# Layer 1's rows of a four-layer graph network: split into fp16 parts first, and turned by transposing DMA transfers

**Profiler page.** How to read it: one execution, slowest core, us unless ns; L and a number is a source line. 1 busy time by engine, 2 the same in 40 slices (tenths; PEclk the granted TensorE clock), 3 DMA queues, 4 the chain that set the end, 5 groups by cost and what they waited for, 6 DMA issues and landing times.

```text
span 1605.6 us, 37728 instructions
## 1 busy us (share of the span) xinstructions
PE 1459.8 (91%) x10451; PEld 947.2 (59%) x10451; DVE 1322.7 (82%) x5036; ACT 1039.6 (65%) x3417; POOL 1064.5 (66%) x1548
## 2 busy tenths in 40 slices
PE   3799999999999999999999999999999999998753
PEld 2456666565665666566566656666566656665431
DVE  3367989898988889888998989898898988988742
ACT  3166677677676767767676767677676777777632
POOL 1377777677776767777676768767676776776510
PEclk6699999999999999999999999999999999999865
DMA  3000000000000000000000000000000000000000
GB/s 90 13 14 28 2 28 27 28 27 27 26 27 1 26 27 27 27 26 27 0 27 27 27 27 27 27 27 2 26 27 27 27 27 26 13 15 14 1 27 13
DMA packets 37671, 37.27 MB, mean 23 GB/s; under 512 B 2352, under 2 KB 37424, under 8 KB 37552
## 3 DMA queue, kind: packets, MB, share of 16 engines
q1 hardware_dynamic: 37552, 36.12, 6.8%
HBM read 19.34 MB, written 16.78 MB: 22 GB/s over the span
## 4 chain that ended last, share of the span: by engine, by line
PE 69%; DVE 12%; issue 6%; ACT 6%; DVEq 1%; POOL 0%; ACTq 0%; POOLq 0%
PE R L434 27%; PE S L510 11%; PE O L434 5%; PE PT L519 5%; PE R L427 4%; PE PV L532 4%; PE R L577 4%; PE R L570 4%; DVE e_masked L1015 4%; PE R L476 3%; DVE e_leaky L1007 2%; PE R L471 2%; ACT e_sum L730 2%; ACT probs L708 2%; DVE t_low L899 1%
## 5 line engine op out<-in xcount | busy, mean ns | idle before, releaser
L708 ACT ACTIVATE probs<-scores,negmax 128x128 f32<-128x128 f32 x1024 | 395.4, 391 | 3.2 <-DVE negmax L963 3.2
L963 DVE CUSTOM_DVE_ANT_0 scores<-S,mask 128x128 f32<-128x128 f32 x1024 | 235.5, 285 | 79.6 <-PE S L510 74.0
L1288 POOL TENSOR_TENSOR probs<-probs,rsums 128x512 f32<-128x512 f32 x256 | 265.0, 1040 | 38.1 <-DVE rsums L973 37.6
L510 PE MATMUL S<-k_wide,qT 128*128 128x512 f32 x512 | 270.1, 609 | 3.7 <-DVE negmax L963 3.7
L1281 POOL TENSOR_SCALAR k_wide<-kT,head_rows 128x512 f32<-128x512 f32 x256 | 205.3, 818 | 68.0 <-DVE kT L946 67.5
L1217 POOL TENSOR_SCALAR xhat<-x,negmean,rstd 128x256 f32<-128x256 f32 x384 | 218.1, 579 | 21.2 <-POOL rstd L1208 21.2
L708 ACT ACTIVATION_READ_ACCUMULATOR probs<-scores,negmax 128x1 f32 x1024 | 195.6, 191 | 0.0
L872 DVE BATCH_NORM_STATS2 stats<-x 128x6 f32<-128x256 f32 x512 | 185.8, 415 | 8.7 <-DMA x<-in_x 4.2
L663 ACT ACTIVATE hT_high<-R 128x512 f16<-128x512 f32 x192 | 114.1, 594 | 104.3 <-PE R L427 103.1
L1264 POOL TENSOR_TENSOR relsq<-relT 128x512 f32<-128x512 f32 x32 | 33.3, 1040 | 213.3 <-DVE relT L906 213.3
L519 PEld LDWEIGHTS PT<-ident,probs 128*128 128x128 f32 x1024 | 123.8, 141 | 54.4 <-issue 34.2
(11 more groups left out here) (174 smaller groups left out, 4083.5 us busy)
## 6 DMA issues: line engine op xcount, KB each, us to landing
x<-in_x SPq DMA_DIRECT2D x32, 512.0 KB, 3.4
out<-x SPq DMA_DIRECT2D x32, 512.0 KB, 3.3
k_wide<-in_L_gnn_Wq SPq DMA_DIRECT2D x2, 256.0 KB, 4.3
k_wide<-in_L_gnn_Wk SPq DMA_DIRECT2D x2, 256.0 KB, 4.6
k_wide<-in_L_gnn_Wv SPq DMA_DIRECT2D x2, 256.0 KB, 4.9
k_wide<-in_L_gnn_Wo SPq DMA_DIRECT2D x1, 256.0 KB, 5.3
k_wide<-in_L_gnn_W SPq DMA_DIRECT2D x1, 256.0 KB, 3.9
k_wide<-in_L_gnn_a SPq DMA_DIRECT2D x1, 256.0 KB, 4.2
```

The costliest lines, as they stand in the source:

```text
L510: last = mm(S.tensor[:], qT[g.parity][:, m, b * N:(b + 1) * N], k_wide[g.parity][:, m, b, :, :].rearrange("p h n -> p (h n)"), start=True, ...
L708: last = activation(probs[:, u % 4, h, :], scores1[:, u % 2, h, :], ACT.Exp, scale=-1.0, bias=negmax[:, u, h:h + 1], accum_out=sums[:, u, ...
L963: last = v.tensor_tensor_reduce(scores1[:, u % 2, h, :], S.tensor[:, h * N:(h + 1) * N], mask1[:], -1.0, BIG, ALU.add, ALU.min, negmax[:, ...
L1288: p.tensor_tensor(probs[:, u % 4, :, :], probs[:, u % 4, :, :], rsums[:, u, :].unsqueeze(2).to_broadcast([P, HQ, N]), ALU.mult)\
```

**Starting point.**

- time, median of 3 runs: 1610.67 us (1610.09 to 1613.4)
- span of the profiled execution: 1605.6 us
- mean granted TensorE clock: 0.952
- PE busy: 1459.8 us (91%), 10451 matmuls
- DVE busy: 1322.7 us (82%)
- POOL busy: 1064.5 us (66%)
- ACT busy: 1039.6 us (65%)
- chain that ended last, by engine: PE 69%, DVE 12%, issue 6%, ACT 6%

**Computes.**

```python
h = jnp.maximum(_layernorm(x, axis=-1), 0.0)
x = x + _L1_gnn_ref(h, adj, Wq, bq, Wk, bk, Wv, bv, Wo, bo)

def _L1_gnn_ref(x, adj, Wq, bq, Wk, bk, Wv, bv, Wo, bo):
    b, n, d = x.shape                        # 128, 128, 256; H = 8, HD = 32
    q = (x @ Wq + bq).reshape(b, n, H, HD)
    k = (x @ Wk + bk).reshape(b, n, H, HD)
    v = (x @ Wv + bv).reshape(b, n, H, HD)
    scores = jnp.einsum('bqhd,bkhd->bhqk', q, k) / jnp.sqrt(jnp.float32(HD))
    scores = scores + (1.0 - adj)[None, None, :, :] * -1000000000.0
    attn = jax.nn.softmax(scores, axis=-1)
    out = jnp.einsum('bhqk,bkhd->bqhd', attn, v).reshape(b, n, d)
    return out @ Wo + bo
```

**Change tried.** The order of turning and splitting is exchanged for layer 1. ScalarE applies the ReLU to `xhat1` straight from SBUF and writes the high part `h1[0]` in the rows' own layout; VectorE writes the low part `h1[1]` from `xhat1` and `h1[0]`. Once both halves of a part are written, SP issues one transfer per part that reads [128, 1024] fp16 (256 KB) from SBUF and writes it transposed to SBUF as eight 128x128 blocks. The keys wait for both transfers. The eight TensorE transposes per group and their PSUM fills are gone; the places of `relu_h1` in the lists of ScalarE and VectorE are those of `relu_hT1`. In SP's list the two transfers stand ahead of the load of the next group and the store of the oldest.

```diff
+        h1 = pair("h1", [P, GB * D])
...
-        hT0, hT1, hT2 = (pair(n, [P, C, COLS]) for n in ("hT0", "hT1", "hT2"))
+        hT0, hT2 = (pair(n, [P, C, COLS]) for n in ("hT0", "hT2"))
+        hT1 = pair("hT1", [P, UNITS, N])
+        hT1_wide = [part[:].rearrange("p (b c) n -> p c b n", c=C) for part in hT1]
...
-        R1 = [bank(f"R1{n}", 4) for n in range(2)]
+        R1 = [bank(f"R1{n}", 3) for n in range(2)]
...
@@ sync
+            @for_group
+            def turn1(g, part):
+
+                if counts(R1[1].filled.at(g.ahead(-1), 3)):
+                    sp.wait_ge(R1[1].filled.sem, R1[1].filled.at(g.ahead(-1), 3))
+                sp.wait_ge(h1_ready[part].sem, h1_ready[part].at(g, C))
+                apart(sp)
+                sp.dma_start(hT1[part][:], h1[part][:], transpose=True)\
+                    .then_inc(h1_turned[part], 16)
...
             def iteration(i):
-                g = i.ahead(1)
-                if g.exists():
-                    load(g)
-                g = i.ahead(-LAST)
-                if g.exists():
-                    store(g)
+                g0, g1, g2, g3, g4, g5 = (i.ahead(-lag) for lag in range(LAST + 1))
+                turn1(g2, 0)
+                turn1(g2, 1)
+                load(i.ahead(1), 0)
+                store(g5, 0)
...
@@ tensor
-            @for_group
-            def turn1(g, c):
-                pe.wait_ge(xhat1_ready.sem, xhat1_ready.at(g, GB))
-                turn(R1[c], g, 0, xhat1, c)
-
             def both_hT1(g):
-                for n in range(2):
-                    pe.wait_ge(R1[n].drained.sem, R1[n].drained.at(g, 1))
+                for part in range(2):
+                    pe.wait_ge(h1_turned[part], g.times(16, 16))
...
                 both_hT1(g)
-                project_T(R1[m], g, 1, w1k_sb, hT1, m)
+                project_T(R1[m], g, 0, w1k_sb, hT1_wide, m)
...
                 weigh_values(g4, 7)
-                turn1(g2, 0)
 
                 scores(g3, 3)
                 turn_probs(g3, 0)
                 layer0(g1, 3)
-                turn1(g2, 1)
                 project_out(g4, 0)
...
@@ scalar
-            def relu_hT1(g, c):
-                high_out(R1[c], g, 0, hT1[0][:, c, :], hT1_high, ACT.Relu)
+            def relu_h1(g, c):
+                act.wait_ge(xhat1_ready.sem, xhat1_ready.at(g, GB // C * (c + 1)))
+                if c == 0 and counts(g.times(16)):
+                    act.wait_ge(h1_turned[0], g.times(16))
+                half = slice(c * COLS, (c + 1) * COLS)
+                activation(h1[0][:, half], xhat1[:].rearrange("p b d -> p (b d)")[:, half], ACT.Relu)\
+                    .then_inc(h1_ready[0].sem, 1)
...
@@ vector
-            def relu_hT1(g, c):
-                low_out(R1[c], g, 0, hT1, c, hT1_high)
+            def relu_h1(g, c):
+                dve.wait_ge(h1_ready[0].sem, h1_ready[0].at(g, c + 1))
+                if c == 0 and counts(g.times(16)):
+                    dve.wait_ge(h1_turned[1], g.times(16))
+                half = slice(c * COLS, (c + 1) * COLS)
+                v.scalar_tensor_tensor(h1[1][:, half], xhat1[:].rearrange("p b d -> p (b d)")[:, half], 0.0,
+                                       h1[0][:, half], ALU.max, ALU.subtract).then_inc(h1_ready[1].sem, 1)
...
@@ gpsimd
             def norm1(g, _):
 
-                if counts(R1[1].filled.at(g.ahead(-1), 1)):
-                    pool.wait_ge(R1[1].filled.sem, R1[1].filled.at(g.ahead(-1), 1))
+                if counts(h1_ready[1].at(g.ahead(-1), C)):
+                    pool.wait_ge(h1_ready[1].sem, h1_ready[1].at(g.ahead(-1), C))
                 normalise(1, g, xhat1, x1[g.parity], xhat1_ready)
```

More of the change, by code:

```diff
@@ L264, in build @@
         t0_high = counter("t0_high", C)
-        hT1_high = counter("hT1_high", C)
+        h1_ready = [counter(f"h1_{part}_ready", C) for part in ("high", "low")]
+        h1_turned = [sem(f"h1_{part}_turned") for part in ("high", "low")]
         hT2_high = counter("hT2_high", C)
@@ L353, in _, with load @@
         def _(sp):
-            def load(g):
+            @for_group
+            def load(g, _):
                 if counts(R0.drained.at(g.ahead(-2), 10)):
@@ L358, in load, with store @@
                 sp.dma_start(x0[g.parity][:], x_groups[g.index()]).then_inc(x0_loaded[g.parity], 16)
-            def store(g):
+            @for_group
+            def store(g, _):
                 sp.wait_ge(x4_ready.sem, x4_ready.at(g, GB))
                 sp.dma_start(out_groups[g.index()], x3[g.parity][:]).then_inc(stored[g.parity], 16)
-            load(Group(0, 0))
+            @for_group
+            def turn1(g, part):
[5 more added lines that the diff above has]
+                    .then_inc(h1_turned[part], 16)
+            load(Group(0, 0), 0)
             for dst, src in FIRST_WEIGHTS:
@@ L439, in project_T, with columns @@
                 fill(bank, g, k)
-                last = product(bank.tensor[:], lambda i, c: w[i][:, c, m * P:(m + 1) * P], lambda j, c: hT[j][:, c, :])
+                last = product(bank.tensor[:], lambda i, c: w[i][:, c, m * P:(m + 1) * P], lambda j, c: hT[j][:, c])
                 last.then_inc(bank.filled.sem, 1)
+            def columns(pair_):
+                return lambda i, c, b: pair_[i][:, c, b * N:(b + 1) * N]
             def project(bank, g, k, hT, w, half):
@@ L446, in project @@
                 for n, b in enumerate((2 * half, 2 * half + 1)):
-                    last = product(bank.tensor[:, n * D:(n + 1) * D], lambda i, c: hT[i][:, c, b * N:(b + 1) * N],
-                                   lambda j, c: w[j][:, c, :])
+                    last = product(bank.tensor[:, n * D:(n + 1) * D], lambda i, c: hT(i, c, b), lambda j, c: w[j][:, c, :])
                 last.then_inc(bank.filled.sem, 1)
@@ L464, in layer0 @@
                 elif step < 7:
-                    project(R0, g, step, hT0, w0vT, step - 5)
+                    project(R0, g, step, columns(hT0), w0vT, step - 5)
                 elif step == 7:
@@ L493, in keys @@
                 both_hT1(g)
-                project_T(R1[m], g, 1, w1k_sb, hT1, m)
+                project_T(R1[m], g, 0, w1k_sb, hT1_wide, m)
             @for_group
             def queries(g, m):
-                project_T(R1[m], g, 2, w1q_sb, hT1, m)
+                project_T(R1[m], g, 1, w1q_sb, hT1_wide, m)
             @for_group
             def values(g, half):
-                project(R1[half], g, 3, hT1, w1v_sb, half)
+                project(R1[half], g, 2, lambda i, c, b: hT1[i][:, b * C + c, :], w1v_sb, half)
             @for_group
@@ L508, in scores @@
                 pe.wait_ge(k_wide_ready.sem, k_wide_ready.at(g, m + 1))
-                pe.wait_ge(R1[m].drained.sem, R1[m].drained.at(g, 3))
+                pe.wait_ge(R1[m].drained.sem, R1[m].drained.at(g, 2))
                 last = mm(S.tensor[:], qT[g.parity][:, m, b * N:(b + 1) * N],
@@ L529, in weigh_values @@
                     for n in range(2):
-                        pe.wait_ge(R1[n].drained.sem, R1[n].drained.at(g, 4))
+                        pe.wait_ge(R1[n].drained.sem, R1[n].drained.at(g, 3))
                 for h in range(HQ):
@@ L540, in project_out @@
                 pe.wait_ge(PV.drained.sem, PV.drained.at(g, C))
-                project(O, g, half, attT1, w1o_sb, half)
+                project(O, g, half, columns(attT1), w1o_sb, half)
             @for_group
@@ L690, in relu_hT1 @@
             @for_group
-            def relu_hT1(g, c):
-                high_out(R1[c], g, 0, hT1[0][:, c, :], hT1_high, ACT.Relu)
+            def relu_h1(g, c):
[5 more added lines that the diff above has]
+                    .then_inc(h1_ready[0].sem, 1)
             @for_group
             def queries(g, m):
-                copy_out(R1[m], g, 2, qT[g.parity][:, m, :], func=ACT.Identity, bias=bq_scaled[:, m:m + 1],
+                copy_out(R1[m], g, 1, qT[g.parity][:, m, :], func=ACT.Identity, bias=bq_scaled[:, m:m + 1],
                          scale=q_unscale[:, 0:1])
@@ L700, in values @@
             def values(g, half):
-                copy_out(R1[half], g, 3, v1[g.parity][:, 2 * half:2 * half + 2, :].rearrange("p b d -> p (b d)"),
+                copy_out(R1[half], g, 2, v1[g.parity][:, 2 * half:2 * half + 2, :].rearrange("p b d -> p (b d)"),
                          scale=1 / V_SCALE)
@@ L775, in iteration @@
                 layer0(g1, 2)
-                relu_hT1(g2, 0)
+                relu_h1(g2, 0)
                 attention_out(g4, 1)
@@ L780, in iteration @@
                 layer0(g1, 3)
-                relu_hT1(g2, 1)
+                relu_h1(g2, 1)
                 exps(g3, 2)
@@ L936, in relu_hT1 @@
             @for_group
-            def relu_hT1(g, c):
-                low_out(R1[c], g, 0, hT1, c, hT1_high)
+            def relu_h1(g, c):
[5 more added lines that the diff above has]
+                                       h1[0][:, half], ALU.max, ALU.subtract).then_inc(h1_ready[1].sem, 1)
             @for_group
```

(6 more changed lines are left out.)

**After the run.** New time over old: 1.0339, so slower.

The changed kernel takes 1662.28 us (median of 4 runs, 1660.08 to 1665.52) against 1610.38 us for the kernel before, run beside it: a ratio of 1.0339, 95% interval 1.0305 to 1.0373.

A forecast was written before the change was run, and what follows sets the result against it. TensorE, running its products in program order, was taken to bound the kernel where the change acts. 1610.7 us plus 32 x 1.9 = 61 us of idling gave 1672 us, range 1598 to 1840 us; slower 0.74, faster 0.22.

The forecast's parts named there:

- That the last low part, the transfer and the keys would form a chain that TensorE cannot fill: At the keys, after layer 1's second low part: they wait for the second transfer, starting 1.9 us later; TensorE idles.
- That the removed transposes would shorten the path by little: Layer 1's eight transposes per group: 41.8 us in all, 1.3 us per group, removed, not all shortening the path.
- That the transfer would take 4.0 us: The second 256 KB transposing transfer, between the last low part and the keys: estimated at 4.0 us, landing at 825.7.
- the first transfer of a group hold up the second: Layer 1's transfers: if block by block, taking twice as long, and the first delays the second, the loss passes 200 us.
- That the low parts would end only 0.3 us later: VectorE's two layer-1 low parts: 841 ns from SBUF against 0.67 us from PSUM, ending some 0.3 us later.
- That each of the 32 groups would lose 1.9 us: At the keys, once per group, TensorE idles 1.9 us with nothing else to run: 32 x 1.9 = 61 us.

**Why the prediction was right, and which of its terms were not.**

The main cause of the loss, in one sentence: with the turn done by a transfer, TensorE waits at the keys, the first product that reads the turned rows, in place of working at transposes that had cost it almost nothing (some 32 to 35 us of the 54), and VectorE's low parts, now with both operands in SBUF, are held up by GpSimd's bias addition (some 18 to 21 us).

**That the last low part, the transfer and the keys would form a chain that TensorE cannot fill: right.** After the change the second low part ends near 757.9 us in one pass of the trace, the transfer is issued at 758.01, lands 3.1 us later, and the keys start at 761.21 after 1.12 us of idleness. With keys, queries and values reading the rows of the group before, so that they need not wait for a transfer of their own pass, the ratio to the kernel before falls from 1.0339 to 1.0137, 2.0% or about 32 us. With GpSimd's bias addition out of the way as well, the same edit takes it from 1.0016 to 0.9796, about 35 us.

**That the removed transposes would shorten the path by little: right.** The forecast gave none of their 41.8 us to the sum. With both delays taken away, the wait for the transfer and the collision with the bias addition, the changed kernel took 1575.04 us; the kernel before with the same move of the bias addition took 1574.15 us. So the 256 matmuls that are gone are worth nothing that these runs show. The first four of a group lay ahead of a product that waits for another result of VectorE, `t_low` of layer 0, in any case, and the 0.4 us that the second four give back per short pass are gone again from layer 3 on, where ScalarE idles 0.29 us for a result of GpSimd that comes 0.37 us later than in the kernel before. That delay came with the moved addition, so whether the 0.4 us would stay gained without it no run shows.

**That the transfer would take 4.0 us: too long.** It took 3.1 us (median of 32) from issue to landing. The bounds at hand were a plain transfer of twice the size at 3.4 us and one of the same size in the crowded start at 5.3 us; the first was the better guide. This term alone was too large by 0.9 us per group. Nor did the first transfer of a group hold up the second: all 64 landed 3.0 to 3.4 us after their issue.

**That the low parts would end only 0.3 us later: the step that failed.** The forecast took 841 ns, the mean of another operation with two SBUF operands (`x<-e_z,x`), as the price of such an operation. Undisturbed, a low part from SBUF takes 0.68 us, the same as from PSUM. But beside GpSimd's bias addition the first one takes 2.14 us, 1.46 more, in about every second pass, and then the scores wait 1.15 us. The 841 ns had been a mean over undisturbed and held-up instances of that operation (691 ns at the shortest, 1057 at the longest). In the kernel before 58 of its 64 instances end 0.53 to 0.55 us after an instruction of GpSimd, as here:

```profile
823.62 1.04 POOL L1288 TENSOR_TENSOR probs<-probs,rsums 128x512 f32<-128x512 f32 x1 [0.49 <-DVE rsums L973]
824.24 0.97 DVE L1065 SCALAR_TENSOR_TENSOR x<-e_z,x 128x512 f32<-128x512 f32 x1
```

So the row already spoke of a queue behind GpSimd and was read as speed. With the addition moved behind the low parts, their mean fell from 1113 to 709 ns. The Trainium skill, "SBUF — State Buffer", section "Who interferes with whom", says of this: "A DVE instruction with two SBUF inputs contends with a GpSimd instruction that reads SBUF". This case's trace agrees: 2.14 us with both inputs in SBUF, and 0.67 us in the kernel before with one input in PSUM, each beside the same addition.

**That each of the 32 groups would lose 1.9 us: right in the sum, not in its parts.** Short and long passes of the loop alternate in both kernels; the short ones lose 2.40 us (44.07 to 46.47 us), the long ones 0.3 us (48.4 to 48.75). In a long pass the bias addition meets another step of VectorE ahead of the low parts, `negmax`, in the kernel before as in the changed one, which then takes 2.18 us; the low parts take 0.68 us each there. TensorE's idle time at the keys, 61 us by the forecast, was 26.6 us, and 38.5 us once the addition was moved. So 1672 us came as close to 1662 us by luck in its sizes: a transfer put too long stood in for a collision that was not seen, and a loss in every pass for a larger one in about every second.

What stays open is why VectorE is late against GpSimd in every second pass of the loop, so that the addition meets `negmax` there and the low part in the others, and what the 12 us ahead of the first full passes consist of (with both delays taken away 3 us of them were left). No run takes either apart.

**What to carry to other kernels.**

A transfer that replaces work of the engine that bounds the kernel saves only what that work cost on the path; its latency (3.1 us here) has to be covered by a distance in the program between its last input and its first reader, which here was 2.4 us. Before moving an operand from PSUM to SBUF, look at what GpSimd does at that moment: an operation of VectorE with both operands in SBUF took 0.68 us alone and 2.14 us beside a GpSimd addition. And where the shortest and the longest instance of an operation differ much, the mean is not its price, but a sign of something that holds it up; one wait that moved a GpSimd addition out of the way made the kernel before 31 us faster (1574.15 against 1605.51 us), although another operation of VectorE, `x<-e_z,x`, then took 1014 instead of 841 ns in the mean.

**What the runs showed of the hardware that was not expected.**

VectorE's `negmax`, a scaling of 4 numbers per partition, took up to 2.18 us when it met GpSimd's 2.38 us addition, and 0.35 us on average when the addition was moved away (1.09 before). It has one tensor as input, beside one scale per partition, both in SBUF. The Trainium skill, "SBUF — State Buffer", section "Who interferes with whom", says that copies and `tensor_scalar` operations whose operands meet certain conditions can enter a mode in which they contend with GpSimd too. The trace shows the wait; whether that mode or the scale as a second input brings it no run here shows.

The transposing transfer of [128, 1024] fp16 within SBUF took 3.1 us from issue to landing, of which 1.23 us show as issue on SP, and the second one of a group, issued 1.45 to 5.6 us behind the first, landed in the same time (3.0 to 3.4 us over all 64).
